# A selective state space layer: half of the drives on TensorE from diagonals of B, states summed by accumulated transposes, y and z by token, decays in SBUF

**Profile.** The page is one execution under the profiler, slowest core; times in us unless marked ns, Lnnn a source line. Parts: engine busy times, 40 slices in busy tenths (PEclk is TensorE's granted clock), DMA queues, the critical chain, the costliest instruction groups (busy, mean ns, idle before and its releaser), DMA issues.

```text
span 9439.9 us, 77488 instructions
## 1 busy us (share of the span) xinstructions
PE 7589.4 (80%) x16016; PEld 2989.1 (32%) x16016; DVE 9004.8 (95%) x8375; ACT 4165.4 (44%) x6373; POOL 7137.5 (76%) x4486
## 2 busy tenths in 40 slices
PE   7778788788887888878888778887887878888777
PEld 3333333333333333333333333333333323333332
DVE  7999999999999999999999999999999999999998
ACT  4444444444444444444444444444444444444443
POOL 4777777777777777777777777777777777777778
PEclk9999999999999999999999999999999999999999
DMA  3222222222222222222222222222222222222222
GB/s 112 71 76 73 70 72 70 79 77 65 76 67 78 76 67 75 67 77 76 67 76 68 74 77 68 75 68 76 77 77 67 76 66 77 77 66 76 65 73 68
DMA packets 346380, 693.58 MB, mean 73 GB/s; under 512 B 22945, under 2 KB 23969, under 8 KB 341730
## 3 DMA queue, kind: packets, MB, share of 16 engines
q1 hardware_dynamic: 345826, 687.65, 26.4%
HBM read 651.66 MB, written 35.91 MB: 73 GB/s over the span
## 4 chain that ended last, share of the span: by engine, by line
issue 37%; DVE 30%; POOL 23%; PE 5%; ACT 4%; DVEq 1%; POOLq 0%; ACTq 0%; DMA 0%; SPq 0%
POOL hbuf L897 22%; DVE hbuf L761 12%; DVE hbuf L751 10%; DVE act_mem L710 3%; PE y_acc L450 2%; ACT decay L530 1%; PE bank L428 1%; PE bank L408 1%; DVEq L154 1%; DVE gate_bc L776 1%; DVE act_mem L767 1%; DVE dt L726 1%; DVE v L735 1%; DVE xs L698 1%; DVE stats L670 1%
## 5 line engine op out<-in xcount | busy, mean ns | idle before, releaser
L897 POOL TENSOR_TENSOR hbuf<-hbuf,bc 128x512 f32<-128x512 f32 x4096 | 6458.8, 1592 | 2269.3 <-DVE hbuf L761 2158.4
L450 PE MATMUL y_acc<-hbuf,ident 128*128 128x512 f32 x8192 | 4369.4, 640 | 1288.7 <-POOL hbuf L897 1246.8
L761 DVE TENSOR_TENSOR_SCAN hbuf<-decay,hbuf 128x512 f32<-128x512 f32 x4096 | 4840.5, 1205 | 323.9 <-ACT decay L530 323.2
L530 ACT ACTIVATE decay<-dt,a_neg 128x508 f32<-128x508 f32 x4096 | 2802.7, 687 | 4371.7 <-DVE hbuf L761 4340.6
L751 DVE TENSOR_TENSOR hbuf<-v,bc 128x1024 f32<-128x1024 f32 x2048 | 3067.9, 1498 | 2.6
L450 PEld LDWEIGHTS y_acc<-hbuf,ident 128*128 128x128 f32 x8192 | 1490.9, 198 | 3847.9 <-POOL hbuf L897 2731.3
L408 PE MATMUL bank<-xnt,w_in 128*128 128x512 f32 x4096 | 2116.9, 636 | 102.2 <-ACT act_mem L563 61.1
L408 PEld LDWEIGHTS bank<-xnt,w_in 128*128 128x128 f32 x4096 | 813.1, 203 | 1240.6 <-issue 1009.0
L438 PE MATMUL bank<-w_out,act_mem 128*128 128x512 f32 x2048 | 957.8, 596 | 3.9 <-POOL act_mem L904 3.9
L710 DVE SCALAR_TENSOR_TENSOR act_mem<-bank,conv_k,act_mem 128x508 f32<-128x508 f32 (+2 forms) x768 | 547.2, 713 | 19.5 <-ACT act_mem L580 18.7
L438 PEld LDWEIGHTS bank<-w_out,act_mem 128*128 128x128 f32 x2048 | 396.7, 194 | 514.2 <-issue 514.2
(11 more groups left out here) (53 smaller groups left out, 1809.1 us busy)
## 6 DMA issues: line engine op xcount, KB each, us to landing
bc<-bc_dram SPq DMA_DIRECT2D x1024, 512.0 KB, 4.9
xs<-in_x SPq DMA_DIRECT2D x32, 1024.0 KB, 9.1
x_res<-in_x SPq DMA_DIRECT2D x32, 1024.0 KB, 7.7
gate_bc<-gate_rows_dram SPq DMA_DIRECT2D x32, 1024.0 KB, 6.7
out<-x_res SPq DMA_DIRECT2D x32, 1024.0 KB, 7.2
act_mem<-in_ada_wt SPq DMA_DIRECT2D x3, 2048.0 KB, 17.5
w_in<-in_in_proj_wt SPq DMA_DIRECT2D x2, 2048.0 KB, 17.1
w_out<-in_out_proj_wt SPq DMA_DIRECT2D x1, 2048.0 KB, 23.0
```

The lines of the kernel that those rows point to most:

```text
L450: pe.matmul(y_acc[:, kb], ident[:], hbuf[:, c % NSLOT], start=(n == 0), stop=(n == N - 1)) \
L530: nc.scalar.activation(seq3(decay[:, c % 2])[:, :, 1:T], seq3(dt[:, k])[:, :, 1:T], ACT.Exp, scale=a_neg[:, k, n:n + 1]).then_inc(s_decay, 1)
L761: dve.tensor_tensor_scan(t, decay[:, c % 2], t, 0.0, ALU.mult, ALU.add).then_inc(s_scan, 1)
L897: nc.gpsimd.tensor_tensor(hbuf[:, c % NSLOT], hbuf[:, c % NSLOT], bc[:, s % NBC, 1], ALU.mult).then_inc(s_hc, 1)
```

**Old kernel.**

| | before |
|---|---|
| time, median of 3 | 9437.73 us (9435.09 to 9437.87) |
| span of the profiled execution | 9439.9 us |
| VectorE (DVE) busy | 9004.8 us, 95% |
| TensorE (PE) busy | 7589.4 us, 80% |
| GpSimd (POOL) busy | 7137.5 us, 76% |
| ScalarE (ACT) busy | 4165.4 us, 44% |
| DMA | mean 73 GB/s |
| mean granted TensorE clock | 0.942 |

**Computes.**

```python
ada = jnp.einsum('bc,ec->be', jax.nn.silu(c), ada_w) + ada_b
shift, scale, gate = jnp.split(ada, 3, axis=1)
xn = _layernorm(x, ln_g, ln_b) * (1.0 + scale[:, None, :]) + shift[:, None, :]
x_in, z = jnp.split(jnp.einsum('bsd,ed->bse', xn, in_proj_w), 2, axis=-1)
u = silu(causal_conv(x_in, conv_w) + conv_b)
dt_r, B, C = jnp.split(jnp.einsum('bsd,ed->bse', u, x_proj_w), [64, 80], axis=-1)
dt = softplus(jnp.einsum('bsr,dr->bsd', dt_r, dt_proj_w) + dt_proj_b)
A = -jnp.exp(A_log)
# for every token t, in order
h = h * jnp.exp(dt_t[:, :, None] * A) + (dt_t * u_t)[:, :, None] * B_t[:, None, :]
y_t = jnp.einsum('bdn,bn->bd', h, C_t)
# after the loop
y = (y + u * D_param) * silu(z)
return x + gate[:, None, :] * jnp.einsum('bsd,ed->bse', y, out_proj_w)
```

**Change tried.** A unit is now 128 x 1024: one channel tile, four states, two of the four sequences; a group has 64 of them, and two make a chunk. The drive of the even unit of a chunk (sequences 0 and 1) is a TensorE product of v, transposed to have tokens on the partitions, with diagonal matrices of B that GpSimd makes from the identity; it lies in PSUM. The drive of the odd unit (sequences 2 and 3) is made by VectorE in SBUF as before. Decays are written to SBUF. The weighing by C stays on GpSimd, with 1024 columns in a call, in a ring of four units. The sum over states is an accumulated transpose on TensorE, eight of 128 x 128 for each unit, with the skip term u * D as its first terms; so y has tokens on the partitions. z is projected by token too, gating is one VectorE product from PSUM, and the gated y is transposed back for the output projection. v is made on GpSimd instead of VectorE. The buffers of x, the gate and the residual are halved, and the z and output weights share one memory and are loaded again in every group.

```diff
-        act_mem = sb("act_mem", [P, 3, K, TOK])
+        u_mem = sb("u_mem", [P, 2, K, TOK])
+        zt = sb("zt", [P, 2, SEQS, D])
+        wzo = sb("wzo", [P, 2, KD, D])
-        dt = sb("dt", [P, K, TOK])
-        v = sb("v", [P, K, TOK])
-        hbuf = sb("hbuf", [P, NSLOT, TOK])
-        bc = sb("bc", [P, NBC, 2, TOK])
+        bd = sb("bd", [P, NQ, 2, 4, T])
+        dt = sb("dt", [P, 4, TOK])
+        v = sb("v", [P, 4, TOK])
+        vt = sb("vt", [P, 2, 2, 2, P])
+        dec = sb("dec", [P, 2, SEQS, 4, T])
+        hbuf = sb("hbuf", [P, HRING, 2, 4, T])
+        c_bc = sb("c_bc", [P, 2, 4, SEQS, T])
+        b_bc = sb("b_bc", [P, 2, 4, 2, T])
-        y_acc = ps("y_acc", [P, KH, TOK])
-        decay = ps("decay", [P, 2, TOK])
+        drive = ps("drive", [P, 2, 2, 4, T])
+        y = ps("y", [P, 2, SEQS, P])
...
# TensorE
-            def add_states(g, c):
-                half, n, kb = c // (4 * N), c // 4 % N, c % 4
-                wait(pe, s_hc, upto(UNITS, g, c + 1))
-                pe.matmul(y_acc[:, kb], ident[:], hbuf[:, c % NSLOT], start=(n == 0), stop=(n == N - 1)) \
-                    .then_inc(s_sum, 1)
+            def multiply_drive(g, i):
+                kq, nq, kb, _, k = parts(i)
+                pair = i // 2 % 2
...
+                wait(pe, s_scan, upto(UNITS, g, i - 3))
+                for b in range(2):
+                    mm = pe.matmul(drive[:, pair, b].rearrange("p n t -> p (n t)"), vt[:, kq % 2, kb, b],
+                                   bd[:, nq, b].rearrange("p n t -> p (n t)"), start=True, stop=True)
+                mm.then_inc(s_drv, 1)
+            def add_states(g, i):
+                kq, nq, kb, bp, k = parts(i)
+                if nq == 0 and bp == 0:
...
+                    for b in range(SEQS):
+                        pe.matmul(y[:, kb, b], u[g[1]][:, k, b * T:(b + 1) * T], ident[:],
+                                  start=(b == 0), stop=False, is_transpose=True)
+                wait(pe, s_hc, upto(UNITS, g, i + 1))
+                for b in range(2):
+                    for n in range(4):
+                        end = nq == NQ - 1 and bp == 1 and b == 1 and n == 3
+                        mm = pe.matmul(y[:, kb, 2 * bp + b], hbuf[:, i % HRING, b, n], ident[:],
+                                       start=False, stop=end, is_transpose=True)
+                mm.then_inc(s_sum, 1)
...
+                for h in range(UNITS):
+                    if h % 2 == 0 and not (last and h == UNITS - 2):
+                        multiply_drive(g, h + 2)
...
+                    add_states(g, h)
# ScalarE
-                wait(act, s_scan, upto(UNITS, g, c - 1))
-                nc.scalar.activation(seq3(decay[:, c % 2])[:, :, 1:T], seq3(dt[:, k])[:, :, 1:T], ACT.Exp,
-                                     scale=a_neg[:, k, n:n + 1]).then_inc(s_decay, 1)
+                    wait(act, s_scan, upto(UNITS, g, 2 * c - 2))
+                nc.scalar.activation(dec[:, c % 2, :, n, 1:T], seq(dt[:, k % 4])[:, :, 1:T], ACT.Exp,
+                                     scale=a_neg[:, k, 4 * nq + n:4 * nq + n + 1]).then_inc(s_dec, 1)
# VectorE
-                dve.tensor_tensor(hbuf[:, at:at + 2], v[:, k:k + 2],
-                                  bc[:, s % NBC, 0].unsqueeze(1).broadcast_to([P, 2, TOK]), ALU.mult) \
-                    .then_inc(s_drive, 1)
-                dve.tensor_tensor_scan(t, decay[:, c % 2], t, 0.0, ALU.mult, ALU.add).then_inc(s_scan, 1)
-                    dve.tensor_tensor(v[:, k], dt[:, k], u[ga[1]][:, k], ALU.mult).then_inc(s_dt, 1 if k < KH else 2)
+            def make_drive(g, i):
...
+                wait(dve, s_sum, upto(UNITS, g, i + 1 - HRING))
+                dve.tensor_tensor(hbuf[:, i % HRING],
+                                  seq(v[:, k % 4])[:, 2:4].unsqueeze(2).broadcast_to([P, 2, 4, T]),
+                                  b_bc[:, s % 2].rearrange("p n b t -> p b n t"), ALU.mult).then_inc(s_tt, 1)
+            def scan(g, i):
+                c, bp = i // 2, i % 2
+                o = flat(hbuf[:, i % HRING])
+                if bp == 0:
+                    wait(dve, s_drv, upto(CHUNKS, g, c + 1))
+                    wait(dve, s_dec, upto(4 * CHUNKS, g, 4 * c + 4))
+                    wait(dve, s_sum, upto(UNITS, g, i + 1 - HRING))
+                    b = flat(drive[:, c % 2])
+                else:
+                    wait(dve, s_tt, upto(CHUNKS, g, c + 1))
+                    b = o
+                dve.tensor_tensor_scan(o, flat(dec[:, c % 2, 2 * bp:2 * bp + 2]), b, 0.0, ALU.mult, ALU.add) \
+                    .then_inc(s_scan, 1)
...
+                t = zt[:, half, :, k % KH * P:(k % KH + 1) * P]
+                dve.tensor_tensor(t, y[:, kb], t, ALU.mult).then_inc(s_y, 1)
...
+                    if h % 2 == 0:
+                        make_drive(g, h + 1)
+                    scan(g, h)
# GpSimd
-                nc.gpsimd.tensor_tensor(hbuf[:, c % NSLOT], hbuf[:, c % NSLOT], bc[:, s % NBC, 1],
-                                        ALU.mult).then_inc(s_hc, 1)
-                nc.gpsimd.tensor_tensor(u[g[1]][:, k], u[g[1]][:, k], z[:, k], ALU.mult).then_inc(s_gated, 1)
+                wait(pool, s_scan, upto(UNITS, g, i + 1))
+                nc.gpsimd.tensor_tensor(hbuf[:, i % HRING], hbuf[:, i % HRING],
+                                        c_bc[:, s % 2, :, 2 * bp:2 * bp + 2].rearrange("p n b t -> p b n t"),
                                         ALU.mult).then_inc(s_hc, 1)
+                nc.gpsimd.tensor_tensor(v[:, k % 4], dt[:, k % 4], u[g[1]][:, k], ALU.mult).then_inc(s_v, 1)
+                nc.gpsimd.tensor_tensor(
+                    bd[:, nq],
+                    ident[:].unsqueeze(1).unsqueeze(1).broadcast_to([P, 2, 4, T]),
+                    bt[:, :, 4 * nq:4 * nq + 4].unsqueeze(3).broadcast_to([P, 2, 4, T]),
+                    ALU.mult).then_inc(s_bd, 1)
```

More of the change, by code:

```diff
@@ L57, in mamba_program @@
+    PRODUCTS = {"ada": KC, "gate": KC, "conv": KD, "z0": KD, "z1": KD, "zn": KD, "out": K, "xdbl": K,
+                "dt": 1, "dtn": 1, "turn": 1, "gt": 1, "gtp": 1, "vt": 1, "vtn": 1, "bturn": 1}
+    SHORT = ("turn", "gt", "gtp", "vt", "vtn", "bturn")
+    PLAN = {h: [] for h in range(UNITS)}
     END = {}
     def lay(fills, begin, end):
[L61 to L68, removed]
@@ L69, in lay @@
-        return fills
[L71 to L97, removed]
+        def cost(f):
+            return 0.5 if f[0] in SHORT else 1.0
@@ new lines, in lay @@
+        total = sum(PRODUCTS[f[0]] * cost(f) for f in fills)
+        at = 0.0
+        for f in fills:
+            for j in range(PRODUCTS[f[0]]):
+                h = int(begin + at * (end - begin) / total)
+                at += cost(f)
+                if PLAN[h] and PLAN[h][-1][0] == f:
+                    PLAN[h][-1] = (f, PLAN[h][-1][1], j + 1)
+                else:
+                    PLAN[h].append((f, j, j + 1))
+                END[f] = h
+        return fills
+    FILLS = lay([("dt", 2), ("gtp", 6), ("z0", 3), ("gtp", 7), ("dt", 3), ("z1", 0), ("z1", 1), ("z1", 2),
+                 ("vt", 1), ("z1", 3), ("turn", 0), ("turn", 1)], 0, 13.3)
@@ new lines, in mamba_program @@
+    REST += lay([("gt", 4), ("xdbl", 0)], 47.5, 51.5)
+    REST += lay([("zn", 0), ("bturn", 0), ("dtn", 0), ("dtn", 1), ("gt", 5), ("zn", 1)], 51.5, 58)
+    REST += lay([("vtn", 0), ("zn", 2)], 59, 62.4)
+    FILLS += REST
+    FIRST += REST
+    FOR_NEXT = ("zn", "turn", "conv", "xdbl", "bturn", "dtn", "vtn")
+    LAST = [f for f in FILLS if f[0] not in FOR_NEXT]
+    SETUP = [("ada", j) for j in range(2 * KD)] + [("turn", b) for b in range(SEQS)]
+    SETUP += [("conv", e) for e in range(K)] + [("zn", b) for b in range(3)]
@@ L99, in left_out @@
+    SETUP += [("xdbl", 0), ("bturn", 0), ("dtn", 0), ("dtn", 1), ("vtn", 0)]
+    TAIL = [("gtp", 6), ("gtp", 7)] + [("out", b) for b in range(SEQS)]
+    assert len(FILLS) % 2 == 0
+    ROOT_AT = (5, END["turn", 1] + 7)
+    SILU_Z0, SILU_B, SILU_C = 5, END["conv", 3] + 2, END["conv", 7] + 2
+    BD_AT = (END["bturn", 0] + 2, 60, 62, 63)
     def left_out(f, first, last):
-        if f[0] in ("z0", "gate"):
+        if f[0] == "gate":
             return not first
-        return first and f[0] == "out" or last and is_next(f)
@@ L105, in mamba_program @@
[L105 to L108, removed]
+        return first and f[0] in ("out", "gtp") or last and f[0] in FOR_NEXT
     def due(g, h, first, last, kind, lag):
@@ L116, in due @@
                     yield g, f[1]
-                if at == h + PAIRS and not first:
+                if at == h + UNITS and not first:
                     yield before(g), f[1]
@@ L298, in run_groups, with wait_read, wait_dt @@
+        def wait_read(eng, g, what):
+            b, used, _ = fill_no(g, what)
+            wait(eng, s_free[b], used + 1)
+        def wait_dt(eng, g, k):
+            wait_read(eng, *((g, ("dt", k)) if k > 1 else (before(g), ("dtn", k))))
         def run_groups(eng, group):
```

(295 more changed lines are left out.)

603 lines of the change are left out of this document (298 added, 305 removed).

**Outcome.** New time over old: 1.0519, so slower.

The changed kernel took 9927.32 us (9922.67 to 9928.81) against 9436.41 us for the kernel before on the same chip: a ratio of 1.0519, 95% interval 1.0504 to 1.0534, so 491 us or 5.2% slower. The profiled execution spans 9926.9 us.

What follows compares the result with a forecast made beforehand. The prediction took the turns of VectorE and GpSimd as the bound: drives 1230, odd scans 2355, weighings 4915 and other GpSimd work 805 us, together 9305 us, with the rest hidden. Predicted 9300 us, range 8400 to 9800.

Steps and rivals of the forecast that it cites:

- The mechanism: VectorE and GpSimd: a VectorE operation with both inputs in SBUF and a GpSimd operation take turns.
- the list of what takes turns: VectorE and GpSimd: drives 1230 us, odd scans 2355 us, weighings 4915 us, GpSimd's v, diagonals and residual 805 us.
- the sum of the turns: VectorE and GpSimd: operations that must take turns come to 9305 us together, against 9438 us.
- should hide behind GpSimd: VectorE: even scans and small work, some 3400 us, were to run behind GpSimd's work and add no time.
- the prediction's first step: VectorE: half of the drives, 1024 calls of 1498 ns, and v's multiplication go; busy time falls below 7500 us.
- 7750 us of busy time: TensorE: loses y products (4369 us), gains about 2190 us for drives and 2340 us of transposes.
- 2340 us: TensorE: some 19,500 transposes at 0.12 us each.
- Not the bound: TensorE: with 7750 us of busy time it would not be the bound while its clock holds.
- while its clock holds: TensorE: the condition under which its 7750 us of busy time would not be the bound.
- The rival of the prediction: Turns taken with idle gaps, four-unit ring too short for TensorE's bursts: 9750 us; no own chance, slower 0.36 in all.
- If SBUF scans didn't collide: VectorE and GpSimd: only 6950 us take turns, TensorE's 7750 us is nearest the bound, time near 8300 us; no own chance.

**Why the prediction was wrong.**

The forecast was 9300 us, a little faster than before, in a range of 8400 to 9800 us and with a chance of 0.58 for faster and 0.36 for slower; measured were 9927 us, 5.2% slower than before.

- **Main cause of the outcome: the scans of the odd units now read both inputs from SBUF, and VectorE and GpSimd exclude each other for nearly their whole length.** With that one operand read from PSUM in place of SBUF (the odd units then hold the states of the even drive, with the same operations in the same order), and nothing else changed but one wait that was met already, the changed kernel took 9110 us in place of 9927: the collision, with all that follows from it, costs 818 us, and without it the change would have been 3.5% faster than before (ratio 0.965) and not 5.2% slower. In the kernel before, with one scan operand moved from PSUM to SBUF, the time rose from 9440 to 12418 us. The Trainium skill says the same under "SBUF — State Buffer", section "SBUF: two separate sides": a VectorE instruction with two SBUF inputs contends with a GpSimd instruction that reads SBUF, and the one that comes second blocks fully. The traces agree: a weighing of 2.35 us that began just after a scan of 2.26 us took 4.25 us.
- **The mechanism was forecast, and as a mechanism it was right.** The prediction named the odd scans as new members of the list of what takes turns (drives, weighings, GpSimd's other work) and left the even ones, with their drive in PSUM, out. Even scans take 2275 ns in the changed kernel, with or without a weighing beside them.
- **The step that failed: the sum of the turns was taken for the time.** The prediction added up 9305 us of operations that must take turns and said that even scans and VectorE's small work, some 3400 us, "should hide behind GpSimd". They did so only in part. Worked out from the spans of the timeline between 3000 and 4200 us, some operation that takes turns, small ones counted too, was under way in 88% of the changed kernel, about 8760 us of the whole. In a further 10.6%, about 1050 us, VectorE ran work that is free of turns while GpSimd was idle. How such a stretch comes about is seen here, GpSimd having ended its last weighing at 4807.53:

```profile
4807.69 1.23 DVE L890 TENSOR_TENSOR hbuf<-v,b_bc 128x1024 f32<-128x1024 f32 x1
4808.83 2.28 DVE L905 TENSOR_TENSOR_SCAN hbuf<-dec,drive 128x1024 f32<-128x1024 f32 x1
...
4811.19 2.35 POOL L1022 TENSOR_TENSOR hbuf<-hbuf,c_bc 128x1024 f32<-128x1024 f32 x1 [3.66 <-DVE hbuf L905]
```

The even scan could run beside a weighing, but the only weighing left was that of its own result, so GpSimd waited 3.66 us. Such waits for a scan come to 2180 us in all. The turns themselves took 8760 us and not 9305: that sum was some 6% too large, in part because it was made of single spans where turns follow one another more closely. The time that it left out, some 1170 us with the stretches in which both engines were idle, was larger than this error.

- **The kernel before would have shown the gap.** The same list, made from its own rows, is 4096 x 1.26 us of weighings, 2048 x 1.20 us of drives and some 650 us of small ones, about 8270 us, where 9440 us were measured. A sum that misses the known time by 1170 us can't be compared with that time as if it had no gap. Sum against sum, 9305 against 8270 us, pointed to slower, though it gives too much: 1035 us, where 491 us were measured. By the same window of the timeline, turns were under way in about 85% of the kernel before, some 8020 us; so they grew by about 740 us, and the rest of the time shrank from about 1420 to 1170 us.
- **VectorE's busy time didn't fall below 7500 us, as the prediction's first step had it,** but to 8512 us. Half of the drives did go, but one that is left took 2135 ns in place of 1498, as it is held up for longer, and odd scans took 2554 ns.
- **TensorE: the total was near, in part by luck.** 7750 us of busy time were forecast and 7966 us measured. But the 19,456 transposes come to 2907 us by their rows, where 2340 us had been put; rows of matmuls overlap one another and add up to more than the busy time, so such terms can't be added to it exactly. "Not the bound" held in the main: with three quarters of the drive products' columns taken away the time fell by 160 us, to 9767 us, which is a third of the loss of 491 us, and VectorE's wait for the summed ring fell from 266 to 183 us. The condition "while its clock holds" was not quite met: the mean granted clock was 0.913, against 0.942 before. But with those columns away it was lower still, 0.874, and the kernel faster. No run varied the clock alone.
- **The rival of the prediction, idle gaps and a short ring for 9750 us,** was the nearest of its cases. Gaps there were, but waits for other engines in VectorE's list weren't what cost the time: with VectorE's small operations one unit later, 844 us of its waits for ScalarE and TensorE went and the time fell by 84 us, to 9843 us. A longer ring was not tried.
- **If SBUF scans didn't collide, the prediction gave 8300 us;** 9110 us were measured with them out of the way. There some operation that takes turns is under way in only 73% of the same window, and GpSimd is idle for 3027 us before its weighings. VectorE is busy for 85% of that span, and still waits for ScalarE (344 us for softplus, 246 us for the first tap) and for TensorE (240 us for the output, 185 us for the ring). TensorE is busy for 83%, at a mean granted clock of 0.953. Which of these is the bound wasn't tried and stays open.

**What to carry to other kernels.**

Before an operand of a VectorE operation is moved from PSUM to SBUF, look whether its other input lies in SBUF too and whether GpSimd is busy at that time; if both hold, both engines' durations have to be added, not overlapped. Make a model of such turns for the kernel that has been measured first. The difference of two such sums gave the direction here, which one sum against a measured time did not. Its size stays rough, as here 1035 us for a loss of 491 us, since the gap between sum and time changes too. A wait that is taken off an engine's row is a gain only if the chain that ends last is shorter without it: here 844 us of waits were worth 84 us.

**What the runs showed that was not expected.**

- A scan holds GpSimd off for nearly its whole length, although it goes through only one column in about 2.2 ns (1024 columns in 2.26 us) against 1.2 ns for the product that makes the drive (1024 columns in 1.19 us). A weighing that began 0.15 us into one ended 2.14 us after it, nearly the 2.35 us that it takes alone.
- VectorE operations of two columns took 1.7 us in the mean in the changed kernel, held up by GpSimd's work: of three in a row, those with a weighing or another GpSimd operation under way took 2.24, 1.19 and 2.28 us, and the next, with GpSimd idle, 0.16 us. The rows below are of the root of the normalisation, made twice in each group now in place of once; mean ns is the second number.

```profile
L849 DVE TENSOR_SCALAR newton<-newton 128x2 f32<-128x2 f32 x64 | 109.4, 1709 | 2.2
L847 DVE TENSOR_TENSOR newton<-newton,var_eps 128x2 f32<-128x2 f32 x64 | 108.5, 1696 | 2.2
```

- TensorE's accumulated transposes of 128 x 128 come to 16384 in 2418 us of busy time, 0.148 us each. That is a little over half of what the sums over states took before as products with the identity (8192 of them, 4369 us).
